# Eight rows of every fourth tile's gather moved to one-row SyncE transfers

### Which function is being tuned?

```python
src, dst = (edge_index[0], edge_index[1])
edge_input = jnp.concatenate([x[src], edge_attr], axis=-1)
messages = _gelu(edge_input @ mW1 + mb1) @ mW2 + mb2
gates = jax.nn.sigmoid(_gelu(edge_input @ gW1 + gb1) @ gW2 + gb2)
aggregated = jax.ops.segment_sum(messages * gates, dst, num_segments=x.shape[0])
```

### Which lines change?

Each group's last tile now gets its rows from two sides: the indirect gather takes lanes 0 to 119, and SyncE brings lanes 120 to 127 by eight transfers of one row each. For this SyncE loads a list of those source numbers (8 for each of the 208 groups) once into a part of `max_feat`, which is free in this phase, reads eight of them into registers in every group, and uses them as row numbers of `table0`. Before its loop SyncE now waits until `table0` is stored, and in each step, between the attribute load and the row transfers, until VectorE has added the group that lay in the buffer. VectorE's add also waits for the eight transfers, on a semaphore of each buffer.

```diff
+DIRECT = 8
...
+        direct_loaded = sem("direct_loaded")
+        direct_gathered = sems("direct_gathered", RING)
...
+        direct_src = max_feat[0:1, 0:NG * DIRECT].bitcast(I32)
...
+            sp.dma_start(direct_src, src_direct).then_inc(direct_loaded, 16)
...
+            sp.wait_ge(direct_loaded, 16)
+            sp.wait_ge(prep_stored[0], 16 * ((NCH + 1) // 2))
+            sp.wait_ge(prep_stored[1], 16 * (NCH // 2))
 
             def load0(step):
...
                 wait(sp, pre_product, at - RING + 1)
                 sp.dma_start(stream[:, slot, 0:P], edge_attr_t[:, bass.ds(at * P, P)])\
                   .then_inc(attr_loaded[slot], 16)
+                nodes = nc.values_load_multi_w_load_instructions(
+                    direct_src[0:1, bass.ds(at * DIRECT, DIRECT)], engines=[mybir.EngineType.SP], min_val=0,
+                    max_val=N - 1, skip_runtime_bounds_check_because="sources are node numbers")[1]
+                wait(sp, pre_added, at - RING + 1)
+                for i in range(DIRECT):
+                    sp.dma_start(rows[P - DIRECT + i:P - DIRECT + i + 1, slot, 3 * ROW0:4 * ROW0],
+                                 table0[bass.ds(nodes[i], 1), :]).then_inc(direct_gathered[slot], 16)
             walk_edges(sp, 0, load0)
...
                 for j in range(GROUP):
+                    lanes = P - DIRECT if j == GROUP - 1 else P
                     nc.gpsimd.indirect_dma_start(
-                        rows[:, slot, j * ROW0:(j + 1) * ROW0], None, table0[:, :],
-                        bass.IndirectOffsetOnAxis(ap=indices[:, slot, j:j + 1], axis=0)).then_inc(gathered[slot], 16)
+                        rows[0:lanes, slot, j * ROW0:(j + 1) * ROW0], None, table0[:, :],
+                        bass.IndirectOffsetOnAxis(ap=indices[0:lanes, slot, j:j + 1], axis=0))\
+                      .then_inc(gathered[slot], 16)
...
                     wait(dve, gathered[slot], (turn + 1) * 64)
+                    wait(dve, direct_gathered[slot], (turn + 1) * 16 * DIRECT)
```

More of the change, by code:

```diff
@@ L92, in hold, with gnn @@
     engine.sem_inc(passed, 1)
-def gnn(nc, x, src_lanes, dst_lanes, dst_next_lanes, dst_ext, edge_attr_t,
+def gnn(nc, x, src_lanes, dst_lanes, dst_next_lanes, dst_ext, src_direct, edge_attr_t,
         mW1, mb1, mW2, mb2, gW1, gb1, gW2, gb2, uW1, ub1, uW2, ub2, ln_g, ln_b,
@@ L1195 @@
         "dst_ext": dst[0:EPAD + 1],
+        "src_direct": src.reshape(NG, GROUP * P)[:, GROUP * P - DIRECT:].reshape(1, NG * DIRECT),
         "edge_attr_t": _np.pad(_np.asarray(inputs["edge_attr_32"]), ((0, EPAD - E), (0, 0)))
```

### Where does the old version spend its time?

How to read it: one execution, slowest core, us unless ns; L and a number is a source line. 1 busy time by engine, 2 the same in 40 slices (tenths; PEclk the granted TensorE clock), 3 DMA queues, 4 the chain that set the end, 5 groups by cost and what they waited for, 6 DMA issues and landing times. The chain is left out here.

```text
span 2364.9 us, 43959 instructions
## 1 busy us (share of the span) xinstructions
PE 1545.5 (65%) x8119; PEld 1147.3 (49%) x8119; DVE 1708.9 (72%) x6985; ACT 592.3 (25%) x1718; POOL 1701.0 (72%) x1794
## 2 busy tenths in 40 slices
PE   5566666666666666665776676666666666666675
PEld 4333433343343443343446666655566655566542
DVE  8777777777777777777657776777777777777767
ACT  5222222222222222222462212212221222212213
POOL 6777777777777777776457777777777777777733
PEclk8778888888888888887778888898888899988986
DMA  5333333333333333333034444444444444444421
GB/s 177 91 91 90 92 91 91 92 89 92 91 90 92 92 89 92 91 90 78 28 100 120 118 119 117 119 118 119 118 117 119 118 119 117 117 120 118 116 73 60
DMA packets 214454, 240.60 MB, mean 102 GB/s; under 512 B 97210, under 2 KB 165562, under 8 KB 214426
## 3 DMA queue, kind: packets, MB, share of 16 engines
q0 software_dynamic: 79872, 164.11, 28.0%
q1 hardware_dynamic: 134182, 76.07, 11.8%
q10 hardware_dynamic: 372, 0.12, 0.0%
HBM read 226.85 MB, written 13.26 MB: 102 GB/s over the span
## 5 line engine op out<-in xcount | busy, mean ns | idle before, releaser
L495 POOL DMA_INDIRECT rows<-table,indices x832 | 801.6, 964 | 258.6 <-issue 255.8
L543 POOL DMA_INDIRECT rows<-table,indices x832 | 793.2, 953 | 267.4 <-issue 243.3
L762 PE MATMUL ps<-onehot,msg 128*97 128x128 f32 x1664 | 290.4, 329 | 392.4 <-DVE sum_feat L1018 389.4
L762 PEld LDWEIGHTS ps<-onehot,msg 128*97 128x97 f32 x1664 | 234.4, 197 | 551.4 <-DVE sum_feat L1018 529.8
L668 ACT ACTIVATE ends<-ps,is_end 128x96 f32<-128x96 f32 x832 | 215.6, 342 | 829.8 <-PE ps L846 826.4
L752 PE MATMUL ps<-w_edge,stream 128*128 128x384 f32 x832 | 412.7, 633 | 0.0
L1106 DVE TENSOR_TENSOR_SCAN scanned<-stream,ps 96x512 f32<-96x512 f32 x208 | 252.8, 1215 | 198.3 <-PE ps L838 195.7
L990 DVE TENSOR_TENSOR pre<-rows,ps 128x768 f32<-128x768 f32 x208 | 198.5, 954 | 234.1 <-DMA rows<-table,indices 231.5
L838 PE MATMUL ps<-ident,rows 128*96 128x128 f32 x832 | 147.6, 305 | 278.5 <-DMA rows<-table,indices 277.7
L1085 DVE TENSOR_SCALAR onehot<-columns,dst_rel 128x128 f32<-128x128 f32 x832 | 248.8, 299 | 97.5 <-PE ps L854 91.9
L1009 DVE TENSOR_SCALAR onehot<-columns,dst_rel,gate 128x128 f32<-128x128 f32 x832 | 285.9, 344 | 31.7 <-DVE gate L999 16.3
(11 more groups left out here) (112 smaller groups left out, 1211.1 us busy)
## 6 DMA issues: line engine op xcount, KB each, us to landing
stream<-same_dst SPq DMA_DIRECT2D x208, 192.0 KB
rows<-table,indices POOLq DMA_INDIRECT x1664
stream<-in_edge_attr_t SPq DMA_DIRECT2D x208, 64.0 KB, 2.1
indices<-in_src_lanes SPq DMA_DIRECT2D x416, 2.0 KB, 1.7
table<-rows SPq DMA_DIRECT2D x13, 386.0 KB, 3.4
table<-pre SPq DMA_DIRECT2D x13, 384.0 KB, 2.5
stream<-inv_degree SPq DMA_DIRECT2D x13, 192.0 KB, 2.8
out<-x_nodes SPq DMA_DIRECT2D x13, 192.0 KB, 1.9
```

The source lines that it names most:

```text
L495: nc.gpsimd.indirect_dma_start(rows[:, slot, j * ROW0:(j + 1) * ROW0], None, table0[:, :], bass.IndirectOffsetOnAxis(ap=indices[:, slot, j ...
L543: nc.gpsimd.indirect_dma_start(rows[:, slot, j * ROW1:(j + 1) * ROW1], None, table1[:, :], bass.IndirectOffsetOnAxis(ap=indices[:, slot, j ...
L762: last = nc.tensor.matmul(ps[0:D + 1, 4 + slot % 2, j * P:(j + 1) * P], msg[:, slot % 2, j, :], onehot[:, slot % 2, j, :], start=True, sto ...
```

### How long did it take before?

| what | value |
|---|---|
| time, median of 3 runs | 2358.14 us (2358.06 to 2359.24) |
| span of the profiled execution | 2364.9 us |
| GpSimd busy | 1701.0 us (72%) |
| VectorE busy | 1708.9 us (72%) |
| TensorE busy | 1545.5 us (65%) |
| ScalarE busy | 592.3 us (25%) |
| gathers of the first edge phase | 832, the first at 57.2 us, the last at 1111.1 us |
| DMA engines' mean busy share, 600 to 1100 us | 0.36 |

### Did it help?

New time over old: 1.0332, so slower.

The changed kernel takes 2437.2 us (median of 4 runs, 2434.18 to 2441.18), against 2358.69 us for the kernel before (median of 4, 2358.06 to 2362.48). The ratio is 1.0332, 95% interval [1.0317, 1.0347]: 78.5 us slower. The profiled execution has a span of 2432.4 us.

A forecast was written before the change was run, and what follows sets the result against it. GpSimd's gathers bound the first edge phase at 5.06 us a group; SyncE's eight added transfers would make it the pace by about 0.35 us, 73 us over 208 groups, giving 2430 us, range 2346 to 2520.

The forecast's parts named there:

- GpSimd's gathers set the pace before: First edge phase: gathers of 964 ns about 0.30 us apart set the pace, 5.06 us a group of four.
- Eight rows off a gather save up to 60 ns a group, 12.5 us in all: GpSimd's gathers: if paid row by row, 7.5 ns a row, 60 ns a group, 12.5 us over 208 groups.
- the strongest way to the other side: SyncE's issues cost hardly more than fixed ones, under 5 us a group; GpSimd's saving whole, 2348 us; chance of faster 0.34.
- A transfer with a computed address costs SyncE 0.52 us, 4.2 us for eight: SyncE's loop: each row transfer issue takes 0.52 us, as between two computed-address loads, so eight take 4.2 us a group.
- The reads come on top, without a price: SyncE's loop: eight register reads a group come on top of the transfers; no size was given.
- SyncE's step of 5.4 us, and 0.35 us a group over 208 groups: First edge phase: SyncE's group takes 5.4 us and becomes the pace by about 0.35 us, 73 us over 208 groups.
- The 1.2 us for the rest of the step: SyncE's loop: its work before the change, 1.2 us of the 5.06 us group, beside 3.86 us of waiting.
- GpSimd then waits for indices: First edge phase: SyncE's index load comes behind the previous group's row transfers, so GpSimd waits, about 0.35 us a group.
- A later start, priced at 2.5 us: Before the first index load: SyncE now waits for the table, cutting the saving from 12.5 to 10 us.

### Why the kernel became slower, and which steps of the prediction held

The main cause: reading the eight row numbers and issuing eight one-row transfers make SyncE's own work 5.45 us a group, longer than the 5.07 us that GpSimd needed before, and SyncE became the pace of the phase; its queue, which had waited 683.6 us for gathered rows between 200 and 1100 us, waited no more. With all gathers put back to 128 rows and only SyncE's added work left, the kernel took 2437.6 us, as slow as the change (2437.2); with the transfers left in but the reading of row numbers and the address computations taken out of the loop it took 2376.0 us, and SyncE waited again (224.2 us).

- **GpSimd's gathers set the pace before.** Held. GpSimd's gaps between gathers were 0.30 us without a wait for data, and what was added to the gathers was added to the time: with only the last gather of a group cut to 120 rows, the gathers took 20.1 us more in sum and the kernel 19.9 us more (2378.16 against 2358.3 us).

- **Eight rows off a gather save up to 60 ns a group, 12.5 us in all.** Wrong in sign. I divided 964 ns by 128 rows, and a gather's time is not spent that way. With the last gather cut to 64 rows in all but the first four groups, the gathers took 15.7 us less in sum (785.9 against 801.6 us), so a row was worth about 1.2 ns (15.7 us / (204 x 64)) and not 7.5. Cut to 120 rows they took 20.1 us more, cut to 124 rows 64.5 us more, and cut to 112 rows about the same (3.1 us less). So the strongest way to the other side, 2348 us with SyncE out of the way, could not have come: without SyncE's work the change still costs 20 us. In the changed kernel itself this loss adds nothing to the time, since GpSimd waits for SyncE there; with whole gathers the time was the same.

- **Why 120 and 124 rows are dear** is shown only in part. The order of the measured times goes with the largest number up to 16 that divides the rows: 16 for 128, 112 and 64 (medians of 1.00, 0.98 and 0.90 us), 15 for 120 (1.04 us, and the gather after it is longer too, 1.04 against 0.95 us), 4 for 124 (1.29 us). The Trainium skill, page "DMA: Bandwidth & Descriptors", section "Why a DMA increments its semaphore by 16 and not by 1", states that a DMA is spread over the largest number of engines up to 16 that divides the size of the slowest dimension on both sides, with an exception for some of GpSimd's direct copies. The packets in the traces agree with such a division, though they do not name their engine: by number and size of the packets a whole gather moves in 16 shares of eight rows, one of 112 rows in 16 of seven, one of 64 in 16 of four, one of 120 in 15 of eight, and one of 124 in 4 shares of 31. GpSimd's DMA queue from 200 to 1100 us (packets, MB, share of the time of 16 engines), before and with 124 rows in every fourth gather:

```profile
q0 software_dynamic: 34058, 69.76, 30.0%
q0 software_dynamic: 42788, 65.49, 28.9%
```

That is 48 packets a gather before (34,058 / 711) and 64 with 124 rows (42,788 / 670), so 112 for the short one; 88 of these carry 4 or 24 bytes, against 16 of the 48. Whether GpSimd's longer time comes from these packets, from the few shares or from something else, no run isolates.

- **A transfer with a computed address costs SyncE 0.52 us, 4.2 us for eight.** Too dear: 3.18 us for eight in the timeline, 0.40 us each. The prediction put the difference down to a semaphore wait between the two loads that it took the 0.52 us from, and the traces do not bear that out. In the changed kernel 0.18 us lie between the end of the index load's issue and the start of the attribute load's, with the wait (611.96 to 612.14 us), and 0.19 us on average between two transfers without one ((3.18 - 8 x 0.228) / 7). What differs is the issue itself: 0.33 us for a load of 128 lanes before (0.36 us after), 0.23 us for a transfer of one row.

- **The reads come on top, without a price.** Mis-sized the other way: they were named, but no time for them entered the sum. One instruction read the eight numbers in 692 ns, and from the end of the attribute load to the first transfer it took 1.00 us, against 0.09 us with the reading out of the loop. A first price for such a read stood in the trace of before, on another engine's queue. The view by source line has VectorE's read of four destinations:

```profile
L970 DVEq TENSOR_LOAD <-dst_i x624: 337/342/595, 79.0 to 2280.2; - x156
```

With four rows a group SyncE's read took 464 ns, with eight 692 ns. The Trainium skill, same page, section "Latency and other measured facts", gives such a read a floor of about 600 ns. The reads of four numbers, 342 and 464 ns, lie under that, so here the measurement decides.

- **SyncE's step of 5.4 us, and 0.35 us a group over 208 groups.** Near as a sum, 5.45 us and 0.38 us measured, but by luck, as two errors nearly offset: transfers 1.0 us too dear, the reading about 0.9 us too cheap. The 1.2 us for the rest of the step held (0.61 + 0.36 + 0.20 us). Without rounding the sum is 1.2 + 4.16 us, 0.30 us a group over GpSimd's 5.06 and 62 us in all, not 0.35 and 73. With transfers at 0.40 us and no time for the reading it would have come to 4.4 us, and I would have forecast that it fits. The forecast of 2430 us owes its nearness to that, and its range, 2346 to 2520 us, took in both ways.

- **GpSimd then waits for indices.** Held: GpSimd's idle time rose from 1.22 to 1.57 us a group. Of these 0.35 us the profile puts 0.24 us down to the index load (42.2 us in 659 gathers, against 2.4 us in 711) and the rest to "issue".

- **A later start, priced at 2.5 us.** Did not show: the first gather came at 53.8 us, against 57.2 us in the trace of before.

### What carries over to other kernels?

Before an engine that waits a lot takes over work, add up its whole step in place, register reads and address computations included, and compare it with the period of the loop: idle time of 3.9 us a group was less than the 4.2 us that reading eight numbers and issuing eight small transfers took. Read an instruction's price for less work from a run with less work, not by dividing: an indirect gather of 64 rows took 0.90 us where one of 128 took 0.95 to 1.00, and one of 124 took 1.29. When moving work to another engine loses, measure each half alone: here both halves lost, and only one of them could be seen in the time of the whole.

### What did the runs show of the hardware that was not expected?

GpSimd's time for an indirect gather of 768-byte rows did not go by the count of rows: medians of 1.00 us for 128, 1.29 us for 124, 1.04 us for 120, 0.98 us for 112 and 0.90 us for 64. The 128 rows moved in 16 equal shares and 48 packets, the 124 in 4 shares and 112 packets. One SyncE instruction read eight numbers from on-chip memory into registers in 692 ns and four in 464 ns, by estimate from these two about 57 ns for each further number over a fixed part of some 240 ns. The issue of a one-row transfer took SyncE's queue 0.23 us, that of a load of 128 lanes 0.36 us in the same trace.
